# Key copy, routing tail and output base from VectorE and ScalarE to GpSimd, with a new program order on every engine

**Trace summary.** How to read it: one execution, slowest core, us unless ns; L and a number is a source line. 1 busy time by engine, 2 the same in 40 slices (tenths; PEclk the granted TensorE clock), 3 DMA queues, 4 the chain that set the end, 5 groups by cost and what they waited for, 6 DMA issues and landing times.

```text
span 774.2 us, 21156 instructions
## 1 busy us (share of the span) xinstructions
PE 684.5 (88%) x5954; PEld 571.7 (74%) x5954; DVE 639.4 (83%) x2519; ACT 594.8 (77%) x2610; POOL 209.6 (27%) x296
## 2 busy tenths in 40 slices
PE   3167788999999999999999999999999999989777
PEld 3156676888878787878878787878888787867565
DVE  3736898888888998988888999988888889876743
ACT  3554888787888889787878888897878888884722
POOL 4412020231414131321414140422314141313133
PEclk9667999999999999999999999999999999999888
DMA  6604343233342333223242433322232423312000
GB/s 181 186 14 126 102 114 107 65 84 97 83 124 81 109 96 96 73 81 96 63 122 81 119 85 109 82 82 81 76 101 82 123 81 109 83 30 79 19 1 27
DMA packets 79337, 68.68 MB, mean 89 GB/s; under 512 B 12984, under 2 KB 79296, under 8 KB 79296
## 3 DMA queue, kind: packets, MB, share of 16 engines
q1 hardware_dynamic: 79296, 68.20, 31.6%
HBM read 13.38 MB, written 4.19 MB: 23 GB/s over the span
## 4 chain that ended last, share of the span: by engine, by line
PE 57%; DVE 18%; issue 8%; ACT 7%; SPq 5%; DMA 3%; POOL 2%; DVEq 0%; ACTq 0%; POOLq 0%
PE bank L1430 24%; PE bank L1302 7%; DVE bank L885 7%; PE bank L1290 7%; PE bank L1375 4%; PE bank L1280 4%; PE bank L1331 4%; PE bank L1391 4%; DVE nmax L885 3%; ACT space L590 3%; SPq L365 2%; PE small L1349 2%; ACT space L664 1%; SPq L419 1%; DVE v L1072 1%
## 5 line engine op out<-in xcount | busy, mean ns | idle before, releaser
L590 ACT ACTIVATE space<-bank,nmax 128x128 f32<-128x128 f32 x1024 | 362.3, 413 | 17.1 <-PE small L1349 8.0
L590 ACT ACTIVATION_READ_ACCUMULATOR space<-bank,nmax 128x1 f32 x1024 | 259.2, 254 | 0.0
L1430 PE MATMUL bank<-w_experts,turned_h 128*128 128x512 f32 x768 | 211.0, 410 | 1.3 <-ACT r_exp L681 1.0
L1430 PEld LDWEIGHTS bank<-w_experts,turned_h 128*128 128x128 f32 x768 | 138.7, 193 | 31.5 <-issue 7.1
L885 DVE CUSTOM_DVE_ANT_0 bank<-bank,mask 128x128 f32<-128x128 f32 x512 | 132.0, 321 | 8.3 <-PE bank L1363 5.9
L516 POOL TENSOR_TENSOR space<-space 128x256 f32<-128x256 f32 x128 | 94.9, 742 | 56.5 <-ACT space L664 44.8
L1375 PE MATMUL bank<-ident,space 128*128 128x128 f32 x512 | 80.6, 281 | 13.3 <-ACT space L590 7.2
L832 DVE TENSOR_REDUCE nmax<-bank 128x4 f32<-128x512 f32 x128 | 86.0, 673 | 3.0 <-PE bank L1331 3.0
L1375 PEld LDWEIGHTS bank<-ident,space 128*128 128x128 f32 x512 | 59.6, 143 | 27.4 <-issue 12.5
L909 DVE SCALAR_TENSOR_TENSOR space<-bank,r_c,space 128x256 f32<-128x256 f32 x128 | 61.3, 479 | 22.0 <-ACT space L674 12.2
L664 ACT ACTIVATE space<-bank,r_c 128x256 f32<-128x256 f32 x128 | 54.4, 484 | 22.6 <-PE bank L1430 22.6
(11 more groups left out here) (116 smaller groups left out, 1257.5 us busy)
## 6 DMA issues: line engine op xcount, KB each, us to landing
qs<-q_split SPq DMA_DIRECT2D x192, 128.0 KB, 2.5
ks_in<-k_split SPq DMA_DIRECT2D x96, 128.0 KB, 2.4
ks<-k_split SPq DMA_DIRECT2D x96, 128.0 KB, 2.4
x_in<-in_x SPq DMA_DIRECT2D x16, 256.0 KB, 2.7
c_in<-in_ctx SPq DMA_DIRECT2D x16, 256.0 KB, 3.0
out<-space SPq DMA_DIRECT2D x16, 256.0 KB, 2.2
space<-in_L_ffn_expert_weights SPq DMA_DIRECT2D x3, 512.0 KB, 6.8
w_tok<-w_row SPq DMA_DIRECT2D x64, 4.0 KB
```

What stands on the lines that cost most here:

```text
L590: last = nc.scalar.activation(e[:, u % SLOTS, hh, b, :], scores[:, col:col + P], ACT.Exp, bias=nmax[:, u, hh * PAIR + b:hh * PAIR + b + 1] ...
L1430: last = nc.tensor.matmul(bank[:, bank_of(f"f{f}"), :], turned_h3[:, xp, c, b * TOK:(b + 1) * TOK], WE[:, wp, c, col:col + 2 * D], start=( ...
```

**Old kernel.**

| what | value |
|---|---|
| time of the profiled execution / its span | 776.02 us / 774.2 us |
| busy share PE, DVE, ACT, POOL | 88%, 83%, 77%, 27% |
| of 300 to 450 us: PE, DVE, ACT, POOL busy | 144.14, 135.36, 125.77, 39.98 us |
| granted TensorE clock in that stretch | 1.00 |
| share of the chain that ended last: PE, DVE, issue, ACT | 57%, 18%, 8%, 7% |
| VectorE's small routing operations (128x2 to 128x16), each | 0.15 to 0.17 us |
| GpSimd's 128x2 TENSOR_SCALAR (L468) | 0.219 us |
| ScalarE's `base` (L674), two a group | 503 ns each |
| its wait for the routing (L1017) in 300 to 450 us | 11.6 us in 4 waits |

**Task.**

```python
# self-attention, 16 heads of 16: the output uses v of the *query's own* row times the column sum of the softmax
scores = einsum('neax,nebx->neab', Q * scale, K * 1)
A = softmax(scores, axis=2)
Out = einsum('neab,neax->neax', A, V)          # then Out @ Wo + bo
# cross-attention, local window |i-j| <= 64 within 128 tokens
attn = softmax(where(local_mask, q @ k.T / 4, -inf)); ctx = attn @ v      # then @ Wo + bo
# experts
probs = softmax(x @ router_w.T); topk_vals, topk_idx = top_k(probs, 2)
topk_w = topk_vals / (topk_vals.sum(-1) + 1e-06)
expert_out = einsum('nh,eho->eno', x, expert_weights)
out = ((combined + remap_bias) * weights).sum(axis=0)   # combined: the two picked experts, remap_bias: their probs
```

**Change tried.** On GpSimd: the copy `lay_k1`; of the routing `route_weights`, `route_spread` and `route_sum`, with a new semaphore `r_tail` (four counts a group) and a second end signal `bias_routed`; and `base`, which was on ScalarE. VectorE's `route_done` is gone and its chain has 15 steps in place of 18. `route_key` and `low_o2` of VectorE become scalar_tensor_tensor with a factor 1.0. The bank table and the orders of all lists are new; SP issues `store` ahead of `spread_w`.

```diff
+                def lay_k1():                                    # GpSimd
+                    if active(i, PROJECT):
+                        wait_alone(pool, laid["k1"], MOVES * 16 * (gp + 1))
+                        wait_alone(pool, self_scored, UNITS * gp)
+                        nc.gpsimd.tensor_copy(ks1[:].rearrange("r e (g t) -> r e g t", t=8),
+                                              ks1_in[:].rearrange("r g (e t) -> r e g t", t=8)).then_inc(k1_laid, 1)
+                def route_weights():
+                    if active(i, ROUTE):
+                        pool.wait_ge(r_step, 15 * (gr + 1))
+                        nc.gpsimd.tensor_tensor(r_w[:], r_top[:], r_rnorm[:].unsqueeze(2).to_broadcast([P, PAIR, 2]), ALU.mult)\
+                            .then_inc(r_tail, 1)
+                def route_spread():
+                    if active(i, ROUTE):
+                        pool.wait_ge(r_tail, 4 * gr + 1)
+                        nc.gpsimd.tensor_tensor(r_pw[:], r_top[:], r_w[:], ALU.mult).then_inc(r_tail, 1)
+                        for j in range(2):
+                            nc.gpsimd.tensor_tensor(r_wh[j][:], r_hot[j][:], r_w[:, :, j:j + 1].to_broadcast([P, PAIR, EX]), ALU.mult)\
+                                .then_inc(r_tail, 1)
+                def route_sum():
+                    if active(i, ROUTE):
+                        wait_alone(pool, first_summed, EX * gr)
+                        wait_alone(pool, second_scaled, EX * gr)
+                        pool.wait_ge(r_tail, 4 * gr + 4)
+                        nc.gpsimd.tensor_tensor(r_c[:], r_wh[0][:], r_wh[1][:], ALU.add).then_inc(routed, 1)
+                        nc.gpsimd.tensor_tensor(r_bias[:], r_pw[:, :, 0], r_pw[:, :, 1], ALU.add).then_inc(bias_routed, 1)
+                def base():
+                    if active(i, ROUTE):
+                        wait_alone(pool, bias_routed, gr + 1)
+                        wait_alone(pool, stored, 16 * gr)
+                        for b in range(PAIR):
+                            last = nc.gpsimd.tensor_scalar(y[:, b, :], x2[:, b, :], r_bias[:, b:b + 1], None, ALU.add)
+                        last.then_inc(base_ready, 1)
...
 # GpSimd's list: + new place, - old place
                 sum_second()
+                weigh_v()
+                clear_operands()
                 residual2()
-                weigh_v()
+                lay_k1()
+                route_weights()
+                route_spread()
+                route_sum()
+                base()
                 residual1()
                 deviation2()
...
 # ScalarE's list, its end
                 cross_exps(5)
+                copy_turned(4)
                 cross_exps(6)
                 cross_exps(7)
-                copy_turned(4)
-                base()
+                scale_second(0)
+                copy_turned(6)
                 spread_r()
-                copy_turned(6)
-                scale_second(0)
                 scale_second(1)
```

More of the change, by code:

```diff
@@ L40 @@
 BANK_USERS = [
[L41 to L50, removed]
+    ("turn_ctx", CROSS, 2), ("s0", SELF, 3), ("s1", SELF, 6), ("turn_h2", CROSS, 0), ("f4", EXPERTS, 4),
+    ("k2", CROSS, 1), ("s2", SELF, 5), ("o2", ROUTE, 0), ("s3", SELF, 3), ("q2", CROSS, 2), ("s4", SELF, 1),
+    ("v2", CROSS, 0), ("f5", EXPERTS, 5), ("s5", SELF, 6), ("f6", EXPERTS, 1), ("f7", EXPERTS, 4),
+    ("turn_h3", ROUTE, 3), ("s6", SELF, 5), ("turn_h1", PROJECT, 1), ("s7", SELF, 2), ("logits", ROUTE, 6),
+    ("k1", PROJECT, 1), ("c0", CROSS, 0), ("q1", PROJECT, 5), ("c1", CROSS, 4), ("v1", PROJECT, 2),
+    ("c2", CROSS, 0), ("t0", CROSS, 1), ("c3", CROSS, 3), ("t1", CROSS, 6), ("c4", CROSS, 4), ("c5", CROSS, 5),
+    ("attended", CROSS, 1), ("t2", CROSS, 6), ("turn_o1", SELF, 0), ("t3", CROSS, 3), ("f0", ROUTE, 2),
+    ("c6", CROSS, 6), ("t4", CROSS, 4), ("c7", CROSS, 3), ("o1", SELF, 0), ("f1", ROUTE, 5), ("t5", CROSS, 4),
+    ("t6", CROSS, 6), ("f2", ROUTE, 0), ("t7", CROSS, 4), ("f3", ROUTE, 2), ("turn_r", CROSS, 5),
 ]
@@ L276, in decoder_layer @@
         logits_ready, r_maxed, r_exped = sem("logits_ready"), sem("r_maxed"), sem("r_exped")
-        r_step, routed = sem("r_step"), sem("routed")
+        r_step, r_tail, routed, bias_routed = sem("r_step"), sem("r_tail"), sem("routed"), sem("bias_routed")
         expert_ready, base_ready, first_summed, second_scaled, second_summed = (
@@ L430, in iteration @@
                 lay_q2()
+                store()
                 spread_w()
-                store()
                 lay_k1()
@@ L546, in iteration @@
                 sum_second()
+                weigh_v()
+                clear_operands()
                 residual2()
-                weigh_v()
+                lay_k1()
[3 more added lines that the diff above has]
+                base()
                 residual1()
+                clear_v2()
                 deviation2()
-                clear_operands()
-                clear_v2()
             pipeline(pool, iteration)
@@ L666, in scale_second @@
                                              scale=r_c[:, 1, e:e + 1]).then_inc(second_scaled, 1)
[L668 to L675, removed]
                 def router_exps():
@@ L741, in iteration @@
                 high_ctx()
+                high_h2()
                 high_o2()
-                high_h2()
                 self_exps(0)
@@ L750, in iteration @@
                 self_exps(4)
+                scale_second(2)
                 self_exps(5)
-                scale_second(2)
                 high_h3()
+                high_h1()
                 scale_second(3)
-                high_h1()
                 self_exps(6)
@@ L911, in sum_first @@
                             in1=y[:, 0, :], op0=ALU.mult, op1=ALU.add).then_inc(first_summed, 1)
-                STEPS = 18
+                STEPS = 15
                 def stepped(n):
@@ L942, in route_top @@
                         stepped(2 + 6 * j)
+                        if j == 0:
+                            wait(dve, routed, gr)
                         nc.vector.tensor_reduce(r_top[:, :, j], (r_p, r_rest)[j][:], AX.X, ALU.max).then_inc(r_step, 1)
@@ L955, in route_key @@
                         stepped(4 + 6 * j)
-                        nc.vector.tensor_tensor(r_key[:], r_eq[:], falling[:], ALU.mult).then_inc(r_step, 1)
+                        nc.vector.scalar_tensor_tensor(out=r_key[:], in0=r_eq[:], scalar=1.0, in1=falling[:], op0=ALU.mult,
+                                                       op1=ALU.mult).then_inc(r_step, 1)
                 def route_place(j):
@@ L988, in route_invert @@
                         nc.vector.reciprocal(r_rnorm[:], r_norm[:]).then_inc(r_step, 1)
[L990 to L1017, removed]
                 def low_o2():
@@ L1021, in low_o2 @@
                         dve.wait_ge(o2_high, gr + 1)
-                        nc.vector.tensor_tensor(turned_o[:, 1].rearrange("p c t -> p (c t)"),
-                                                o2[:].rearrange("p b n -> p (b n)"),
-                                                turned_o[:, 0].rearrange("p c t -> p (c t)"), ALU.subtract)\
+                        nc.vector.scalar_tensor_tensor(out=turned_o[:, 1].rearrange("p c t -> p (c t)"),
+                                                       in0=o2[:].rearrange("p b n -> p (b n)"), scalar=1.0,
+                                                       in1=turned_o[:, 0].rearrange("p c t -> p (c t)"),
+                                                       op0=ALU.mult, op1=ALU.subtract)\
                             .then_inc(o2_split, 1)
@@ L1173, in divide_o2 @@
                                                 o2[:].rearrange("p b n -> p (b n)"), ALU.mult).then_inc(o2_divided, 1)
[L1175 to L1181, removed]
                 low_ctx()
                 self_max(0)
+                low_h2()
                 low_o2()
-                low_h2()
                 self_max(1)
@@ L1191, in iteration @@
                 self_invert(0)
+                aggregate1()
+                low_k2()
+                self_max(3)
+                normalize1()
+                self_invert(1)
                 add_x2()
-                aggregate1()
+                self_max(4)
                 statistics_x2()
-                self_max(3)
-                self_invert(1)
+                self_invert(2)
                 aggregate_x2()
-                self_max(4)
-                self_invert(2)
-                low_k2()
@@ L1201, in iteration @@
                 sum_first(2)
-                low_q2()
                 self_max(5)
+                add_v2()
                 normalize3()
-                normalize1()
-                self_max(6)
                 self_invert(3)
                 sum_first(3)
+                low_q2()
                 self_invert(4)
+                low_h3()
+                self_max(6)
+                low_h1()
                 self_max(7)
-                low_h3()
-                low_h1()
```

(98 more changed lines are left out.)

**Effect.** Slower: a run takes 1.6% more time than it did.

The changed kernel takes 787.53 us (median of 4 runs, 785.57 to 790.8) against 776.0 us before (774.23 to 776.77): a ratio of 1.0156, 95% interval 1.0117 to 1.0195. It is slower by 11.5 us, and 760 us with a range of 742 to 779 was predicted. In the two later rounds, in which the experiments ran, the kernel before took 775.34 and 776.39 us. The profiled execution took 790.8 us with a span of 789.0 us.

What follows compares the result with a forecast made beforehand. VectorE was taken to set the pace only in the first 14.5 us of each 43.07 us iteration, PE in the rest; 1.0 us saved over 16 iterations or so gave 776.5 - 16 = 760 us, range 742 to 779.

Steps and rivals of the forecast that it cites:

- The split of the iteration of before: Steady iteration, 43.07 us: 14.5 us through ScalarE and above all VectorE, then 28.6 us through PE's matmuls nearly alone.
- Some 2.3 us an iteration off VectorE: Key copy, 1.23 us, and seven routing operations of about 0.16 us leave VectorE, all behind the v1 add.
- VectorE's stretch has 2.3 us less to do: Between v2 and v1 adds: 1.8 us cross_max and 0.75 us v2 add leave, two routing steps of 0.16 us enter.
- 16 iterations or so: Steady loop: the count by which 1.0 us saved an iteration was multiplied, giving 16 us.
- The strongest way to the other side: GpSimd's tail delivers routed and base late, stopping VectorE and PE 0.7 us more than won per iteration: about 788 us; slower 0.21.
- The 1.0 us an iteration: Steady iteration: the part of the 2.3 us off VectorE's stretch counted as shortening it, handoffs and PE's share taking some.
- the 16 us of the sum: Whole kernel: total gain forecast from 1.0 us an iteration, taking 776.5 us to 760 us.
- the order makes use of the room: PE's stretch: work leaving VectorE makes room; one cross_max of 1.8 us goes there, behind the v1 add.

**Why the prediction was wrong.**

The main cause of the 11.5 us: the new order puts long GpSimd instructions beside VectorE instructions that cannot run while they do. With only the bias add of x1 moved ahead in GpSimd's list and the key copy moved behind the last deviation, the kernel took 771.72 us in place of 787.53 us; with one wait that holds GpSimd's clearing back until the first normalisation is done, 779.05 us; with both, 766.78 us, under the 776 us of the kernel before.

- **The split of the iteration of before was read rightly:** 14.5 us in which VectorE sets the pace, then 28.6 us of PE.
- **"Some 2.3 us an iteration off VectorE" is the step that failed first.** The work left, but two comparisons of 128x16 grew from 0.17 us to 1.18 and 1.64 us, 2.5 us together, and the third normalisation from 1.16 to 1.65 us; only the first r_hot fell, from 0.78 to 0.15 us. VectorE's busy time per iteration rose from 135.41 / 150 x 43.07 = 38.9 us to 137.39 / 150 x 43.49 = 39.8 us; with the two GpSimd steps moved it was 37.9 us. The sum had no term for what a GpSimd instruction does to a VectorE one beside it, though the profile before held such cases: an r_hot of 0.78 us beside GpSimd's product of v at 344.44 us, and a normalisation of 1.16 us for two beside the expert sums at 371.09 us. The table of the profile before, which gives 0.15 to 0.17 us for each of VectorE's small routing operations, is wrong for this one: the mean of r_hot is 476 ns in the same stretch and its median over the whole span 172 ns, and that was the sign. The Trainium skill, GPSIMD Engine Reference, Key points, says that GpSimd shares its SBUF interfaces with VectorE and contends with instructions in a two-port mode or with two SBUF inputs; by that rule, the trace agrees, with 1.18 us for 0.17 us. Beside a memset it does not: there two weight splits with two SBUF inputs took 1.10 us where they took 1.08 us.
- **"VectorE's stretch has 2.3 us less to do" failed too.** The cross maximum that leaves the stretch was put at 1.8 us, the sum of durations that overlap: in the kernel before, its four parts pass from 346.79 to 347.74 us, about 1.0 us, and the v2 add takes 0.66 us until the next instruction starts (334.51 to 335.17 us). By these rows it was about 1.4 us and not 2.3. And in the changed kernel the stretch does not end at the v1 add: the slow r_hot pushes back the last two cross maxima (359.12 to 361.2 us), and PE, whose own stretch begins at 361.91 us, waits for the exponentials that follow them. With the same lists but all work back on VectorE and ScalarE, PE's own stretch began right behind the v1 add (355.73 us, 13.4 us into the iteration), so the place of the steps in the lists alone does not say where it ends.
- **The fill was left out.** The sum had only "16 iterations or so". In the first iteration 11.8 us of memsets stretched one normalisation from 0.73 to 10.65 us, and holding them back won 8.5 us.
- **The strongest way to the other side, a late routing tail behind a 5 us key copy, was the wrong mechanism.** Its 788 us meets the measured 787.53 us by luck. GpSimd's copy took 1.89 us and not 5.1: the estimate scaled a two-input add to a one-input copy. The Trainium skill, GPSIMD Engine Reference, Engine selection, has two-input operations about twice as slow as on VectorE and one-input ones near line rate; here the copy was 1.5 times VectorE's 1.23 us. Tail and base took 3.6 us (359.11 to 362.72 us), as estimated, and GpSimd waited 0.38 us for VectorE's last routing step, not the other way round; in the steady iteration the expert sums behind the tail waited for PE's products and not for it.
- **The 1.0 us an iteration was not far off, for a case that was not built.** With the two GpSimd steps moved and the clearing held back the iteration is 42.09 us, 0.98 us under before, and the kernel takes 766.78 us: 9.2 us less than before, not the 16 us of the sum. But the reason given, that the order makes use of the room, is only half of it: the new order with all work back on VectorE and ScalarE, the bias add moved and the clearing held back takes 784.93 us, with an iteration of 43.14 us; there taking the waits out won nothing (784.54 us with them). In the steady iteration VectorE then stood before its key copy until the keys' DMA landed at 356.74 us, 0.02 us ahead of it. Only move and order together were faster than the kernel before; a later place of the key copy in VectorE's list was not tried. Why the fill under the new order is 7.5 us longer when the work stays on VectorE remains open.

**What to carry to other kernels.**

Work given to GpSimd, or a GpSimd step moved in its list, must be laid against VectorE's list in time: each VectorE instruction with two SBUF inputs, and each tensor_scalar or copy from SBUF to SBUF, can be held for the whole rest of the GpSimd instruction beside it, be it ever so small itself (a 0.17 us comparison took 1.64 us here, and the first key copy of the kernel before, on VectorE, 2.05 us in place of 1.23 us beside a memset of 0.95 us). Look in the groups for operations whose mean is far above their median or above others of the same shape, and then in the timeline at what GpSimd runs then. One-off work such as clearing tiles deserves the same look, since it cost 8.5 us here.

**What the runs showed of the hardware that was not expected.**

- The 128x16 comparisons that met a GpSimd instruction were not slowed in proportion; they ended when it ended. Started 0.14 and 0.28 us into a bias add and a key copy, they ended 0.04 and 0.02 us after them. Where several GpSimd instructions follow one another, the wait can pass over more than one: in the changed kernel the two halves of the first normalisation took 7.05 and 3.67 us, the first over three memsets.
- GpSimd is held as well. In the first iteration of the kernel with the clearing held back, its key copy took 2.78 us (1.89 us in the steady iteration) while three 128x1024 splits of VectorE with two SBUF inputs took 6.26 us (3.50 us in the changed kernel).
- Instructions with a PSUM input ran beside GpSimd instructions at their usual length. In the kernel before, the v2 add from PSUM took 0.75 us beside the bias add of x1 (334.65 to 335.93 us), the instruction that later held r_eq. In the changed kernel masked maxima took 0.33 us each beside the product of v (351.84 to 352.90 us), and the x1 add from PSUM 0.69 us beside `base` (360.86 to 362.72 us). The statistics of x1, which have one SBUF input, took their usual 0.75 us for two there.
- Memsets, which read nothing, hold back tensor_scalar but not a scalar_tensor_tensor with two SBUF inputs. With both edits in, beside the memsets that ran from 6.68 to 18.1 us, VectorE from 0 to 25 us:

```profile
9.46 2.52 DVE L1114 TENSOR_SCALAR bcol<-bcol_raw 128x2 f32<-128x2 f32 x4 [2.84 <-DMA bcol_raw<-in_L_xattn_bk]
...
12.67 1.10 DVE L828 SCALAR_TENSOR_TENSOR w_q<-space,w_q 128x256 fp32r<-128x256 f32 x2
```

The four bias scalings took 2.52 us (0.38 us in the kernel before), the two weight splits 1.10 us (1.08 us before). In the changed kernel such a split beside GpSimd's key copy, which does read, took 2.68 us where it took 1.13 us.
